# Row attention behind a group norm on 8 cores: a reordered opening, and the last pair and a half of columns in an order of their own

## The edit

- The 16th and last pair has no loop body of its own any more, and the second column of the 15th pair leaves the body too. In their place stands `finish` on TensorE, with matching lists on the other engines: the maxima of the last two columns are taken early, the last column's transposed scores alternate between two places in PSUM, and the two `out` jobs of the 15th pair and those of the 16th come behind the last weighted sums.
- The sums of the last three columns are made by TensorE from `probs` (32 matmuls of each half in place of 16); GpSimd's `add_keys` falls away for them.
- The last pair's residual goes into `xt`, loaded as soon as `xt` is free, and gets its bias from GpSimd there; the result of the last column has tiles of its own (`og_last`, `ogt_last`, `ogt_even`).
- In the opening ScalarE issues the three stacking DMAs of k group 0 of column 0 in place of SyncE, the v job of column 1 comes before the first scores, units 1 to 3 of the scores follow one another, and the fillers are changed from 8 and 4 to 0 and 6.
- Two paddings between buffers in SBUF are dropped or cut (128 B and 384 B a partition), and the weights stand in one order. SyncE's order changes in places: in each pair q group 3 is stacked ahead of the store, and it sends the last column's shift.

```diff
@@ -49,7 +49,7 @@
...
-              ("v", 1): 3, ("g", 0): 0, ("g", 1): 1}
+              ("v", 1): 3, ("g", 0): 0, ("g", 1): 2}
...
@@ -116,11 +116,8 @@
...
-        w_hi = {n: sb(f"w_hi_{n}", [P, NC, HD], F32R) for n in "vo"}
-        w_lo = {n: sb(f"w_lo_{n}", [P, NC, HD], F32R) for n in "vo"}
-        sb("pad_w", [P, 32])
-        w_hi.update({n: sb(f"w_hi_{n}", [P, NC, HD], F32R) for n in "qkg"})
-        w_lo.update({n: sb(f"w_lo_{n}", [P, NC, HD], F32R) for n in "qkg"})
+        w_hi = {n: sb(f"w_hi_{n}", [P, NC, HD], F32R) for n in "qkvgo"}
+        w_lo = {n: sb(f"w_lo_{n}", [P, NC, HD], F32R) for n in "qkvgo"}
...
@@ -139,9 +136,8 @@
...
         stack_at = nc.sbuf_base
-        stack_home = sb("stack_home", [P, 4 * NH * 2 * S + 112])
+        stack_home = sb("stack_home", [P, 4 * NH * 2 * S + 16])
...
-        neg_max = psum[:, 5, P:P + NQ * NH].rearrange("p (q h) -> p q h", q=NQ)
+
+
+        def neg_max(c):
+            return psum[:, 7 if c >= LAST - 1 else 5, P:P + NQ * NH].rearrange("p (q h) -> p q h", q=NQ)
+
 
         last_sums = (psum[:, 5, 0:S], psum[:, 0, 0:S])
         last_o = (psum[:, 4, 0:S], psum[:, 3, 0:S])
         last_out = (psum[:, 1, 0:C], psum[:, 2, 0:C])
 
         job_psum = [psum[:, bank, :] for bank in (6, 7, 0, 1, 2, 3)]
+
+
+        IN_SM = ((LAST - 1, 3), (LAST, 1), (LAST, 3))
 
 
...
@@ -418,9 +436,8 @@
             load_x(1)
             sp.wait_ge(s_drained["q"], 1)
             stack_column(sp, "q", 0, 0, s_first_stack[0][0])
+            stack_column(sp, "q", 0, 1, s_first_stack[0][1])
             sp.wait_ge(s_drained["k"], 1)
-            stack_column(sp, "k", 0, 0, s_first_stack[0][0])
-            stack_column(sp, "q", 0, 1, s_first_stack[0][1])
...
@@ -435,14 +452,16 @@
...
             stack("q", 1, 1, 2)
...
             def body(pair, half, par, first, left):
                 even, odd = 2 * pair, 2 * pair + 1
+                if left == 0:
...
@@ -453,13 +472,17 @@
...
+                if left >= 1 and not first:
+                    stack("q", pair + 1, 1 - par, 3)
                 if pair >= 2:
                     store_out(pair - 2, par)
-                if left >= 1 and not first:
-                    stack("q", pair + 1, 1 - par, 3)
                 load_rsum(even, 0)
                 if left >= 4:
                     load_x(pair + 4)
+                if left == 1:
+
+                    sp.wait_ge(s_affine, 2 * PAIRS - 3)
+                    sp.dma_start(xt[:, :, :, :], x_cols[:, :, 2 * PAIRS - 2:2 * PAIRS, :]).then_inc(s_xres_last, 16)
                 load_residual(pair, half, par)
                 if left >= 2:
                     load_mask(pair + 2, par)
@@ -467,12 +490,19 @@
                     stack("q", pair + 2, par, 1)
 
             over_pairs(sp, body)
+            load_rsum(LAST - 2, 1)
+            sp.wait_ge(s_shift, LAST + 1)
+            for r in range(2):
+                sp.dma_start(qs[1][SHIFT_ROW + r:SHIFT_ROW + r + 1, :, S:2 * S].bitcast(F32),
+                             shift[NH * r:NH * (r + 1), :].bitcast(F32)).then_inc(s_shift_row, 16)
+            load_rsum(LAST - 1, 0)
...
-            sp.dma_start(out_cols[:, :, 2 * PAIRS - 2, :], xb[:, 1, :, 0, :]).then_inc(s_stored[1], 16)
+            sp.dma_start(out_cols[:, :, 2 * PAIRS - 2, :], xt[:, :, 0, :]).then_inc(s_stored[1], 16)
...
@@ -640,18 +675,34 @@
...
-                    add_keys(odd, 0)
-                    add_keys(odd, 1)
+                if left == 1:
+                    return
+                add_keys(odd, 0)
+                add_keys(odd, 1)
                 add_bo(pair, half, par)
                 normalise(even, 0)
 
+            def last_lo(m):
+
+                pool.wait_ge(s_last_hi, 1 + m)
+                nc.gpsimd.tensor_tensor(ogt_last[1][:, m, :], og_last[:, m, :], ogt_last[0][:, m, :].bitcast(F32), ALU.subtract)\
+                         .then_inc(s_last_lo, 1)
+
             over_pairs(pool, body)
-            og_lo(LAST - 1, 0)
-            for m in range(NM):
-                pool.wait_ge(s_og_hi, LAST + 1 + m)
-                nc.gpsimd.tensor_tensor(ogt[1][1][:, m, :], og_raw[:, m, :], ogt[1][0][:, m, :].bitcast(F32), ALU.subtract)\
-                         .then_inc(s_og_lo, 1)
+            normalise(LAST - 3, 0)
+            og_lo(LAST - 3, 0)
+            add_bo(PAIRS - 2, (PAIRS - 2) // 2, 0)
+            pool.wait_ge(s_xres_last, 16)
+            rows = xt[:, :, :, :].rearrange("p q i c -> p (q i) c")
+            nc.gpsimd.tensor_tensor(rows, rows, bo_row[:, :].unsqueeze(1).to_broadcast([P, NQ * 2, C]), ALU.add).then_inc(s_xb, 1)
+            normalise(LAST - 2, 1)
+            og_lo(LAST - 2, 1)
+            normalise(LAST - 1, 0)
...
@@ -773,15 +825,16 @@
...
+            stack_column(act, "k", 0, 0, s_first_stack[0][0])
+            drain_hi("q", 1, 0, 0)
             stack_column(act, "k", 0, 2, s_first_stack[0][2])
-            drain_hi("q", 1, 0, 0)
+            drain_hi("k", 1, 0, 0)
             stack_column(act, "k", 0, 3, s_first_stack[0][3])
-            drain_hi("k", 1, 0, 0)
-            drain_hi("g", 0, 0, 0)
             act.wait_ge(s_drained["k"], 2)
             stack_column(act, "k", 1, 0, s_first_stack[1][0])
+            stack_column(act, "k", 1, 1, s_first_stack[1][1])
+            drain_hi("g", 0, 0, 0)
             drain_hi("g", 1, 0, 0)
-            stack_column(act, "k", 1, 1, s_first_stack[1][1])
             drain_hi("zt", 0, 1, 1)
...
@@ -835,12 +890,30 @@
...
+
             over_pairs(act, body)
-            og_hi(LAST - 1, 0)
-            act.wait_ge(s_filled["out"], 2 * PAIRS - 2)
-            for m in range(NM):
-                act.wait_ge(s_og, LAST + 1 + m)
-                nc.scalar.activation(ogt[1][0][:, m, :], og_raw[:, m, :], ACT.Copy).then_inc(s_og_hi, 1)
+            og_hi(LAST - 3, 0)
+            exps(LAST - 1, 0)
+            store_rsum(LAST - 2, 1)
+            exps(LAST - 1, 1)
+            exps(LAST - 1, 2)
+            exps(LAST - 1, 3)
+            exps(LAST, 0)
+            store_rsum(LAST - 1, 0)
+            exps(LAST, 1)
+
+            act.wait_ge(s_filled["out"], 2 * PAIRS - 4)
+            og_hi(LAST - 2, 1)
+            exps(LAST, 2)
+            exps(LAST, 3)
+            last_hi(0)
+            act.wait_ge(s_og, LAST)
+            nc.scalar.activation(ogt_even[0][:, :, :], og[:, :, :], ACT.Copy).then_inc(s_og_hi, 1)
+            last_hi(1)
 
...
@@ -1036,8 +1109,8 @@
...
             drain("q", 1, 0, 0)
             maxes(0, 0)
+            row_statistics(1)
             drain("k", 1, 0, 0)
-            row_statistics(1)
...
@@ -1106,6 +1181,25 @@
...
             over_pairs(dve, body)
+
+            dve.wait_ge(s_drained["out"], 2 * PAIRS - 6)
+            maxes(LAST - 1, 0)
+            maxes(LAST - 1, 1)
+            gate(LAST - 3, 0, PAIRS - 2, 0)
+            maxes(LAST - 1, 2)
+            maxes(LAST - 1, 3)
+            split_shift(LAST - 1)
+            maxes(LAST, 0)
+            maxes(LAST, 1)
+            maxes(LAST, 2)
+            reciprocal(LAST - 2)
+            gate(LAST - 2, 1, PAIRS - 2, 0)
+            maxes(LAST, 3)
+            split_shift(LAST)
+            drain("out", 0, PAIRS - 3, 1)
+            reciprocal(LAST - 1)
+            gate(LAST - 1, 0, PAIRS - 1, 1)
+            drain("out", 1, PAIRS - 3, 1)
 
...
@@ -1120,27 +1214,29 @@
...
-                nc.vector.scalar_tensor_tensor(og_raw[:, m, :], gt[1][:, m, S:2 * S], 1.0, last_o[m],
-                                               ALU.add, ALU.mult).then_inc(s_og_raw, 1)
+                nc.vector.scalar_tensor_tensor(og_last[:, m, :], gt[1][:, m, S:2 * S], 1.0, last_o[m],
+                                               ALU.add, ALU.mult).then_inc(s_last_gated, 1)
...
             dve.wait_ge(s_og, LAST - 1)
             last_reciprocal(0)
-            dve.wait_ge(s_og, LAST)
             last_gate(0)
             last_normalise(0)
             last_gate(1)
             last_reciprocal(1)
             last_normalise(1)
+            drain("out", 0, PAIRS - 2, 0)
+            drain("out", 1, PAIRS - 2, 0)
             drain("out", 0, PAIRS - 1, 1)
...
@@ -1310,16 +1407,13 @@
...
-                if c == LAST and unit >= 1:
-
-                    if unit == 1:
-                        scores = sm_psum
-                        pe.wait_ge(s_max[0], 4 * c + 4)
-                        pe.wait_ge(s_max[1], 4 * c + 4)
-                    else:
-                        scores = sm_psum if k else st_psum
-                        pe.wait_ge(s_exp, 4 * c + unit - 1)
+                scores = sm_psum if (c, unit) in IN_SM else st_psum
+                if (c, unit) == (LAST - 1, 3):
+                    pe.wait_ge(s_max[0], 4 * LAST + 4)
+                    pe.wait_ge(s_max[1], 4 * LAST + 4)
+                elif c == LAST:
+
+                    pe.wait_ge(s_exp, 4 * c + unit - 1)
                 elif c > 0 or unit > 0:
                     pe.wait_ge(s_exp, 4 * c + unit)
...
@@ -1353,9 +1447,22 @@
...
```

(143 more changed lines are left out.)

32 lines of the change are left out of this document (22 added, 10 removed).

## What the kernel has to compute

```python
x = x + _L0_conv_ref(_gn(x), mask, ln_w, ln_b, wq, wk, wv, wg, bg, wo, bo)   # x is (1, 256, 256, 256)

def _gn(v, G=32, eps=1e-5):          # statistics over all of H, W and the channels of a group
    g = v.reshape(B_, H_, W_, G, C_ // G)
    return ((g - mean(g)) / sqrt(var(g) + eps)).reshape(v.shape)

def _L0_conv_ref(m, msa_mask, ln_w, ln_b, wq, wk, wv, wg, bg, wo, bo):
    m_norm = (m - mu) * rsqrt(var + EPS) * ln_w + ln_b
    q, k, v = _to_heads(m_norm @ wq.T), _to_heads(m_norm @ wk.T), _to_heads(m_norm @ wv.T)   # 8 heads of 32
    gate = sigmoid(_to_heads(m_norm @ wg.T + bg))
    logits = einsum('bihqd,bihkd->bihqk', q, k) / sqrt(d)    # one 256 x 256 attention per column i and head
    logits = where(pair_mask, logits, -1e9)
    o = einsum('bihqk,bihkd->bihqd', softmax(logits), v)
    return (o * gate * mv) @ wo.T + bo
```

## The kernel as it stood

| | |
|---|---|
| measured, median of 3 | 734.01 us (731.19 to 734.11) |
| the profiled execution | 737.19 us, span of its slowest core 735.6 us |
| spans of the 8 cores | 724.5 to 735.6 us |
| PE, DVE, POOL, ACT busy | 587.3, 554.7, 442.4, 244.1 us |
| chain that ended last, first shares | PE 30%, SyncE's queue 25%, DMA 23%, issue 6% |

### Its profile

How to read it: one execution, slowest core, us unless ns; L and a number is a source line. 1 busy time by engine, 2 the same in 40 slices (tenths; PEclk the granted TensorE clock), 3 DMA queues, 4 the chain that set the end, 5 groups by cost and what they waited for, 6 DMA issues and landing times.

```text
span 735.6 us, 16471 instructions; the slowest of 8 cores (724.5 to 735.6 us)
## 1 busy us (share of the span) xinstructions
PE 587.3 (80%) x5085; PEld 505.6 (69%) x5085; DVE 554.7 (75%) x1130; ACT 244.1 (33%) x323; POOL 442.4 (60%) x444
## 2 busy tenths in 40 slices
PE   0184556445448888899999999999999999999894
PEld 0184546444448677788878879888888788798674
DVE  4877677777765665797887878878888888788663
ACT  0000121000002333455444545454454455455341
POOL 2131222121114656888889888988888899876653
PEclk9999999999999998999999999999999999999987
DMA  8999999999933683767768668678686687686622
GB/s 274 338 342 332 329 335 336 342 331 339 346 124 83 152 185 109 182 165 206 163 182 212 156 194 203 169 211 198 163 227 159 171 207 176 174 205 148 172 74 79
DMA packets 66922, 156.23 MB, mean 212 GB/s; under 512 B 10515, under 2 KB 19322, under 8 KB 58634
## 3 DMA queue, kind: packets, MB, share of 16 engines
q1 hardware_dynamic: 60134, 151.26, 71.4%
q10 hardware_dynamic: 6416, 3.33, 1.7%
q0 software_dynamic: 288, 0.59, 0.3%
HBM read 93.82 MB, written 10.47 MB: 142 GB/s over the span
## 4 chain that ended last, share of the span: by engine, by line
PE 30%; SPq 25%; DMA 23%; issue 6%; DVE 5%; POOL 5%; ACT 4%; ACTq 0%; DVEq 0%; POOLq 0%
DMA xs<-x_groups 16%; SPq L329 12%; SPq L354 9%; PE psum L1266 9%; PE psum L1328 5%; POOL key_sums L612 4%; PE psum L1305 4%; PE psum L1287 3%; DMA qs<-stage_q 3%; ACT probs L693 3%; PE psum L1277 3%; PE psum L1362 2%; DVE gn_stats L858 2%; PE psum L1344 2%; DMA xb<-x_own 1%
## 5 line engine op out<-in xcount | busy, mean ns | idle before, releaser
L858 DVE BATCH_NORM_STATS2 gn_stats<-xs 128x6 f32<-128x512 f32 x256 | 158.1, 681 | 56.6 <-DMA xs<-x_groups 56.3
L943 DVE TENSOR_REDUCE psum<-psum 128x2 f32<-128x512 f32 x256 | 164.8, 689 | 44.7 <-PE psum L1305 42.6
L612 POOL TENSOR_TENSOR key_sums<-probs 128x1024 f32<-128x1024 f32 x62 | 148.0, 2389 | 37.4 <-ACT probs L693 37.1
L693 ACT ACTIVATE probs<-psum 128x1024 f32<-128x1024 f32 x128 | 131.1, 1025 | 93.8 <-PE psum L1328 93.6
L1180 PE MATMUL psum<-tile_dev,mean_weight 128*128 128x8 f32 x128 | 36.4, 358 | 79.2 <-POOL tile_square L530 79.2
L1328 PE MATMUL psum<-qs,ks 99*128 99x256 f32 x512 | 84.2, 287 | 9.2 <-ACT probs L693 6.1
L1180 PEld LDWEIGHTS psum<-tile_dev,mean_weight 128*128 128x128 f32 x128 | 32.8, 317 | 83.7 <-issue 83.7
L1305 PE MATMUL psum<-ks,qs 97*128 97x256 f32 x512 | 85.7, 287 | 4.3 <-DMA ks<-stage_k 2.5
L528 POOL TENSOR_SCALAR tile_dev<-gn_stats,gn_pilot 128x8 f32<-128x8 f32 x64 | 19.8, 309 | 110.6 <-DVE gn_stats L858 97.4
L1305 PEld LDWEIGHTS psum<-ks,qs 97*128 97x128 f32 x512 | 74.7, 191 | 13.3 <-issue 8.0
L1328 PEld LDWEIGHTS psum<-qs,ks 99*128 99x128 f32 x512 | 70.9, 193 | 12.9 <-issue 12.4
(11 more groups left out here) (182 smaller groups left out, 1353.9 us busy)
## 6 DMA issues: line engine op xcount, KB each, us to landing
xs<-x_groups SPq DMA_DIRECT2D x64, 1024.0 KB, 29.1
qs<-stage_q SPq DMA_DIRECT2D x180, 128.0 KB, 2.7
ks<-stage_k SPq DMA_DIRECT2D x180, 128.0 KB, 2.6
xt<-x_own SPq DMA_DIRECT2D x16, 512.0 KB, 4.5
xb<-x_own SPq DMA_DIRECT2D x16, 512.0 KB, 5.4
rsum_all<-rsum_rows SPq DMA_DIRECT2D x31, 256.0 KB, 3.0
out<-xb SPq DMA_DIRECT2D x15, 512.0 KB, 4.6
rsum_rows<-rsum ACTq DMA_DIRECT2D x31, 64.0 KB, 2.4
```

Source lines behind the costliest of these rows:

```text
L612: nc.gpsimd.tensor_tensor(key_sums[:, m, :, :], probs[:, m, 0, :, :], probs[:, m, 1, :, :], ALU.add)\
L693: nc.scalar.activation(probs[:, unit // 2, unit % 2, :, :].rearrange("p g q -> p (g q)"), scores.rearrange("p b n -> p (b n)"), ACT.Exp).t ...
L858: last = nc.vector.bn_stats(gn_stats[:, j, n, :], xs[:, j % STAT_BUFFERS, n * STAT_CHUNK:(n + 1) * STAT_CHUNK])
L943: nc.vector.tensor_reduce(neg_max[:, :, unit + 4 * h], sm_psum[:, h, :].rearrange("p (q k) -> p q k", q=NQ), X, ALU.max, negate=True).then ...
```

## Expected

In the end no engine is full; a chain of waits through key sums, reciprocals and the last residual's load bounds it. 5.3 + 7 - 3 = 9.3 us there, plus 0.7 us in the opening: 10 us, so 724.0 us (719 to 730).

## Measured

New time over old: 0.9853, so faster.

The changed kernel took 722.1 us (median of 4, 721.59 to 722.38), the kernel before 733.21 us in the same comparison (median of 4): a ratio of 0.9853, 95% interval 0.9831 to 0.9876. It is 11 us faster; 724.0 us had been forecast. A few executions of some kernels ran several per cent slower, with a lower granted clock on one die; all times and ratios here are of the others.

The account below looks back on a forecast made before the run.

Parts of the forecast that it names:

- the late residual: End: the last residual's late load holds GpSimd and VectorE before the last column's gate; loading it early gains 5.3 us.
- earlier exponents: End: maxima of both last columns taken ahead and a key sum taken from GpSimd bring the last exponents 7 us earlier.
- work given back: End: two more projection jobs before the store, with GpSimd's chain of low parts in one row, cost some 3 us.
- the opening: Opening: first two score units wait 1.56 and 0.90 us for a stack of k; 0.7 us of gain taken.
- The forecast rival: Steady pairs: dropped paddings and SyncE's new order cost 0.8 us each, 12 us over 15, 738 us; slower chance 0.04.

## Looking back

### Why the prediction was right, and which of its terms missed

The forecast was 724.0 us (719 to 730), from 734.01 us; 722.1 us was measured. Direction, range and main mechanism held. For the end the forecast added 5.3 us (the late residual) and 7 us (earlier exponents) and took off 3 us (work given back), 9.3 us in all. Measured were 5.9, 2.6 and 0.7 us, 7.8 in all. The exponents were oversized by 4.4 us, the work given back by 2.3 us, and the opening and the columns between gave more than forecast. That the total came within 2 us is in part luck, since these misses nearly cancel.

The stretches below are cut at VectorE's CAST that splits a column's maxima, columns 0 to 31, and are means over the eight cores.

**The main cause, the late residual: as forecast.** From the split of column 29 to the end the kernel took 54.71 us before and 46.90 us after. These 7.8 us are most of the 12.2 us that the mean core lost, and most of them come from one 512 KB load. The store that empties its buffer was issued at 709.57 us, and the load stood in SyncE's queue behind that of the reciprocals at 713.89 us, so it was issued at 714.50 us. It held GpSimd, and GpSimd held VectorE's gate of the last column. The forecast took 5.3 us for it; the gap between the last exponents and that gate fell from 6.15 to 1.32 us, 4.8 us. With that load alone moved in the kernel before, the end was 5.0 us shorter (49.69 us), and with that load alone made late in the changed kernel it was 4.0 us longer (50.88 us). The two runs agree from either side. The Trainium skill, "DMA: Bandwidth & Descriptors", section "Rules for kernel authors", has the rule: issue the DMA early, do compute, and wait late. The traces agree: issued 12 us ahead of its use on GpSimd (681.48 and 693.95 us), no engine waits for the load.

**The exponents: forecast 7 us earlier, measured 2.6.** The step took the maxima and the shift for what spaces ScalarE, and the wait before column 30's first exponents did go from 5.10 to 2.84 us on the slowest cores. It did not look at what the new order puts between the transposed scores of column 29: score units of column 30 and a projection job, of which the last score unit waits for a stack of q (1.73 us on the slowest core, 1.22 to 1.95 us on seven of eight). Column 29's second, third and fourth exponents came 9.6, 12.3 and 14.7 us after the split where they had come 8.3, 10.3 and 12.6 us after it. Both parts count: with the new end alone and the stack of q ahead of the store, five cores did not wait for it at all, and the fourth still came at 13.6 us. How tight the wait is, two runs show. With the new end alone and the store ahead of the stack of q in SyncE's queue, TensorE waited 2.71 to 3.57 us on every core, and the last exponents ended at 38.09 us, no earlier than before (37.38 us); with the stack ahead, at 35.22 us. That swap was in the diff, and the prediction counted it only as a danger to the steady pairs. TensorE's mean granted clock in this stretch was also higher after (0.91 to 1.00, against 0.86 to 1.00 on the cores of before); its share in the 2.6 us was not separated.

**What is given back: forecast 3 us, measured 1 us or less.** Two projection jobs more, each 1.4 us of TensorE, do stand behind the last weighted sums. From the last exponents to the end the kernel took 17.33 us before, 11.48 us with the early load alone, and 12.16 us with the whole change, so the load gives 5.9 us and the new order takes 0.7 us of it back (1.0 us if counted from the last column's gate on), which is no more than such a stretch moves by itself. Compared with the kernel before alone this stays hidden, as from the last column's gate to the end these take 11.18 and 10.84 us: there TensorE idled through the load and then ran at a lower clock. In the last 16 us of the kernel before it was busy 6.37 us at a granted clock of 0.67, while after, from 710 us on, the clock was 0.86 to 1.00 on every core.

**The opening: forecast 0.7 us, measured 3.4 us, and by another way.** (The 3.4 us are those of the slowest core.) The forecast took the gain from shorter waits for the stack of k. They did shrink (1.56 and 0.90 us to 0.71 us and none), but ScalarE's queue then issues eight transfers in 7.43 us, and from the end of the statistics to column 1 it takes 0.5 to 0.8 us longer. The gain comes behind it: from column 1 to 2 the mean core took 16.63 us before and 14.43 us after. With the changed opening alone the kernel took 735.55 us against 738.91 us, ratio 0.9954 (0.9934 to 0.9975). That is more than the 1.4 us that the mean core gained up to column 2, and the two slowest cores in the profile of the kernel before are the two that took longest there (19.2 and 18.8 us).

Two things lengthen that stretch. The first is a wait of TensorE for the transfer of column 1's shift, in the timeline of the slowest core of the kernel before:

```profile
277.15 0.72 PE L1328 MATMUL psum<-qs,ks 99*128 99x256 f32 x4 [1.98 <-DMA qs<-shift]
```

The second is TensorE's granted clock, which in the kernel before fell at that point on four of eight cores (0.66 to 0.83 at 275 to 285 us); these took 16.7 to 19.2 us, the others 14.6 to 15.7. All traces together tell them apart. In the four kernels with the old opening 8 of 32 cores had a fall there (16.7 to 19.2 us), each behind a wait for the shift of 0.46 to 1.98 us; 19 waited 0.18 to 1.54 us and kept the full clock (14.9 to 16.4 us); 5 did not wait (14.4 to 14.8 us). In the four kernels with the changed opening none of 32 cores waits for the shift, and all take 14.3 to 14.5 us; their clock falls at 245 to 255 us instead, among short jobs, fillers and waits. The likeliest reason for the wait is a part of the change that the prediction did not name: SyncE issued a 512 KB load of x 4 us ahead of that shift, whose 8 KB then took 5.04 us to land, and in the changed opening it issues the load some 15 us ahead of the split. That load was not moved alone.

The granted values between 0.66 and 0.83 are mixes of the two levels, 1.2 and 2.4 GHz, over the window. The Trainium skill, "TensorE: Matmul & The Clock Gate", section "What's actually happening", says that the throttled state is the default and activity releases it; the eight falls, each behind a wait, agree. That a wait alone sets off a fall was not tried.

**The forecast rival.** The way to a slower time was that dropped paddings and the new order of stacks and stores cost each steady pair 0.8 us, for 738 us. That sum doesn't follow from its terms: 12 us on top of the forecast of 724.0 us are 736 us. There was no such cost. Columns 2 to 29, for which the forecast had no change, got 1.9 us shorter, and with everything but the new end and the order of the stack put back as before, columns 4 to 28 took 345.3 us (346.1 before). In the four kernels that stack q group 3 ahead of the store these columns took 344.4 to 345.3 us, in the four others 345.5 to 346.6 us. So the swap seems to help the steady pairs too, by some 1.3 us in all. Whether the paddings have a share was not tried by itself.

The parts add up: the new end with the stack ahead of the store gave a ratio of 0.9879 and the opening 0.9954, together 0.9834; the whole change has 0.9853, interval 0.9831 to 0.9876. Within these intervals nothing is left for the paddings and the order of the weights.

### To carry to other kernels

In a software pipeline with one body for all turns, the last turn has nothing behind it that hides its waits: follow the chain of the last 50 us and look for transfers whose data were ready long before, and whose issue only waited for a buffer or for a place in a queue. A buffer that the front of the pipeline no longer needs is a free one for the end. When units of another column are moved ahead, ask what each of them waits for: the stack of q, which held TensorE up to 1.6 us on four of eight cores in the kernel before, held it 2.7 to 3.6 us on all of them in the new end, and two entries in the DMA queue's order decided 2.9 us. Look in the opening, too, for a large load that is issued just ahead of a small transfer that an engine needs.

### What the hardware showed that was not expected

- In ScalarE's timeline of the kernel after, eight stacking transfers issued in a row take its queue 7.43 us, and its next activation waits that long:

```profile
238.46 7.43 ACTq L338 DMA_DIRECT2D ks<-stage_k  x8
245.99 0.69 ACT L732 ACTIVATE gt<-psum,bias_g 128x512 f32<-128x512 f32 x1 [7.36 <-issue]
```

  In the kernel before the same activation waited 5.12 us, for TensorE:

```profile
245.30 0.69 ACT L681 ACTIVATE gt<-psum,bias_g 128x512 f32<-128x512 f32 x1 [5.12 <-PE psum L1266]
```

  In the Trainium skill, "DMA: Bandwidth & Descriptors", section "Rules for kernel authors", spreading DMAs over issuing engines saves issue time only; here the engine that took them over paid that time itself.
- A transfer of 8 KB took 5.04 us to land when a 512 KB load and a row of stacks were issued just ahead of it.
- A fall of the granted clock cost some 2 us on top of the wait ahead of it. From column 1 to 2, cores on which TensorE had waited over 1 us for the shift took 15.7 to 16.4 us where the clock stayed full, and 17.3 to 19.2 us where it fell. In the changed opening the clock falls on all eight cores, and that part was only 0.5 to 0.8 us longer in all; its order and its fillers changed too, so this is not the price of the fall alone.
